# Graph layer with experts, one core: the gate's first product in float32r halves, and the choice of expert moved into its batches

## What was changed

The gate's W1 is split into two float32r halves, and so are the turned rows; each of the 16 steps of a batch is three products with them in place of one in float32. `Wg`, padded with zeros to 32 columns for each block of hidden units, becomes the stationary operand of the logits; four blocks of hidden units write the partition groups 0, 32, 64 and 96 of one bank. The logits are copied out by ScalarE, and a product with `pick`, which has ones where the four groups meet, turns them to rows by node and adds the groups. Softmax, choice, ranks and scatters of a batch follow while the next one is computed. The bias and five of the eight blocks of Wd are loaded during the first batches; `choose` becomes `plan`, which loads the other three, splits all eight and works out where the experts' rows begin. The new sbuf tensors that outlive the gate are allocated from the right side. Lines that are removed are not shown.

```diff
+STAGE = 5
+HALF = LB * P // 2
+H_CHUNKS = 12
+GROUP_C = 4
+
+
+def gate(nc, keep, x1, rows, W1, b1, Wg, bg, bd, Wd, order):
...
+        wg = s.sb("n_wg", [P, HC, D])
+        h = s.sb("n_h", [P, H_CHUNKS, HALF])
+        lT = s.sb("n_lT", [P, 2, HALF])
...
+        x_high, x_low = (s.sb(f"n_x_{n}", [P, 2, KC, LB * P], F32R) for n in ("high", "low"))
...
+        pick = s.sb("n_pick", [P, EXP])
...
+            sp.wait_ge(consts, n_consts)
+            for dst, a in ((keep.stage[:, 0].rearrange("p (k h) -> p k h", k=KC), W1.rearrange("(k p) h -> p k h", p=P)),
+                           (wg[:, :, 0:EXP], Wg.rearrange("(c p) e -> p c e", p=P)),
+                           (b1r[:], b1.rearrange("(c p) -> c p", p=P)), (bgb[:], bg.partition_broadcast(P))):
+                sp.dma_start(dst, a).then_inc(loaded, 16)
+            for b in range(batches):
+
+                after(sp, stored, 16 * b)
+                sp.dma_start(both[:, :, 1, :], x1[batch(b), :].rearrange("(t p) c -> p t c", p=P)).then_inc(x1_loaded, 16)
+                if b == 0:
+                    sp.dma_start(keep.bd[:], bd.rearrange("e c -> (e c)").partition_broadcast(P)).then_inc(keep.wd_loaded, 16)
+                    sp.wait_ge(x_low_ready, 1)
+                    for c in range(STAGE):
+                        sp.dma_start(keep.stage[:, c].rearrange("p (e o) -> p e o", o=C),
+                                     Wd[:, c * P:(c + 1) * P, :].rearrange("e p o -> p e o")).then_inc(keep.wd_loaded, 16)
+                sp.wait_ge(xn_ready, b + 1)
+                sp.dma_start(rows_flat[batch(b), :].rearrange("(t p) c -> p t c", p=P),
                              both[:].rearrange("p t two c -> p t (two c)")).then_inc(stored, 16)
             sp.wait_ge(stored, 16 * batches)
+            sp.wait_ge(keep.wd_loaded, 16 * (STAGE + 1))
 
+            nc.gpsimd.memset(blank[:], float(N)).then_inc(consts, 1)
...
+            for r in range(GROUP_C):
+                k = slice(r * D, (r + 1) * D)
+                pool.wait_ge(consts, n_consts - GROUP_C + r)
+                nc.gpsimd.tensor_copy(pick[k, :], keep.ident[k, r * D:r * D + EXP]).then_inc(consts, 1)
             pool.dma_start(order.rearrange("(p r) two -> p r two", p=P), blank[:]).then_inc(blanked, 16)
             pool.wait_ge(blanked, 16)
+            for b in range(batches):
+                pool.wait_ge(placed, b + 1)
+                for t in range(b * LB, (b + 1) * LB):
+                    m = LAST if t == TILES - 1 else P
+                    nc.gpsimd.indirect_dma_start(order, bass.IndirectOffsetOnAxis(ap=keep.where[0:m, t:t + 1], axis=0),
+                                                 keep.entry[0:m, t, :], None).then_inc(scattered, 16)
+            pool.wait_ge(scattered, 16 * TILES)
 
...
+            def square(b):
+                act.wait_ge(xc_ready, b + 1)
+
+                after(act, xn_turned, b)
+                after(act, stored, 16 * b)
                 nc.scalar.activation(both[:, :, 0, :], xc[:], ACT.Square).then_inc(squared, 1)
 
+            def root(b):
+                act.wait_ge(var_ready, b + 1)
                 nc.scalar.activation(sd[:], var[:], ACT.Sqrt).then_inc(sd_ready, 1)
 
+            def high(b):
+                act.wait_ge(xn_turned, b + 1)
+
+                after(act, h_summed, 2 * HC * (b - 1))
+                for k in range(KC):
+                    nc.scalar.copy(x_high[:, b % 2, k, :].rearrange("p (t n) -> p t n", n=P),
+                                   turned[:, :, k, :]).then_inc(x_high_ready, 1)
+
+            def copy_logits(b, q):
+                n = 2 * b + q
+                act.wait_ge(lg_summed, 2 * (n + 1))
+                after(act, tok_ready, b)
+                nc.scalar.copy(lT[:, q, :], lg[:, 0:HALF]).then_inc(lT_ready, 1)
+
+            def exponent(b):
+                act.wait_ge(shifted, b + 1)
+                nc.scalar.activation(prob[:], lgt[:], ACT.Exp).then_inc(exps, 1)
+
+            act.wait_ge(loaded, 64)
+            nc.scalar.copy(keep.w1_high[:], keep.stage[:, 0].rearrange("p (k h) -> p k h", k=KC)).then_inc(x_high_ready, 1)
+            act.wait_ge(b1_turned, 1)
+            square(0)
+            root(0)
+            high(0)
+            act.wait_ge(keep.b1_ready, 1)
+            for b in range(batches):
+                for q in range(2):
+                    for c in range(HC):
+                        m = step_of(b, q, c)
+                        act.wait_ge(h_summed, m + 1)
+
+                        after(act, lg_summed, (m - H_CHUNKS) // GROUP_C + 1)
+                        nc.scalar.activation(h[:, m % H_CHUNKS, :], hp[:, m % 2, 0:HALF], ACT.Gelu,
                                              bias=keep.b1T[:, c:c + 1]).then_inc(h_ready, 1)
+                        if b and (q, c) == (0, 2):
+                            copy_logits(b - 1, 1)
+                        if (q, c) == (1, 2):
+                            copy_logits(b, 0)
+                        if b + 1 < batches and (q, c) == (0, 6):
+                            square(b + 1)
+                        if b + 1 < batches and (q, c) == (1, 0):
+                            root(b + 1)
+                        if b and (q, c) == (1, 3):
+                            exponent(b - 1)
+                        if b + 1 < batches and (q, c) == (1, 6):
+                            high(b + 1)
+            copy_logits(batches - 1, 1)
+            exponent(batches - 1)
...
+            def low(b):
+                v.wait_ge(x_high_ready, KC * (b + 1) + 1)
+                for k in range(KC):
+                    nc.vector.tensor_tensor(x_low[:, b % 2, k, :].rearrange("p (t n) -> p t n", n=P), turned[:, :, k, :],
+                                            x_high[:, b % 2, k, :].bitcast(F32).rearrange("p (t n) -> p t n", n=P),
+                                            ALU.subtract).then_inc(x_low_ready, 1)
+
+            shape = [P, LB, EXP]
+
+            def per_tile(a):
+                return a[:].rearrange("p (t o) -> p t o", o=1).broadcast_to(shape)
+
+            def per_expert(a):
+                return a[:].rearrange("p (o e) -> p o e", o=1).broadcast_to(shape)
+
+            def select(b):
+                v.wait_ge(tok_ready, b + 1)
+                step(nc.vector.tensor_tensor(lgt[:], tok, per_expert(bgb), ALU.add))
+                step(nc.vector.tensor_reduce(a1[:], lgt[:], AX_X, ALU.max))
+                nc.vector.tensor_tensor(lgt[:], lgt[:], per_tile(a1), ALU.subtract).then_inc(shifted, 1)
+                v.wait_ge(exps, b + 1)
+                step(nc.vector.tensor_reduce(a1[:], prob[:], AX_X, ALU.add))
+                step(nc.vector.reciprocal(a1[:], a1[:]))
+                step(nc.vector.tensor_tensor(prob[:], prob[:], per_tile(a1), ALU.mult))
+                step(nc.vector.tensor_reduce(a1[:], prob[:], AX_X, ALU.max))
+                step.mark(nc.vector.tensor_copy(keep.entry[:, tiles(b), 1], a1[:]))
+                step(nc.vector.tensor_tensor(score[:], prob[:], per_tile(a1), ALU.is_ge))
+                step(nc.vector.tensor_tensor(score[:], score[:], per_expert(first), ALU.mult))
+                step(nc.vector.tensor_reduce(a2[:], score[:], AX_X, ALU.max))
+                if b < batches - 1:
+                    nc.vector.tensor_tensor(sel[:], score[:], per_tile(a2), ALU.is_equal).then_inc(sel_ready, 1)
+                else:
+                    step(nc.vector.tensor_tensor(sel[:], score[:], per_tile(a2), ALU.is_equal))
+                    nc.vector.tensor_scalar(sel[:, LB - 1, :], sel[:, LB - 1, :], valid[:], None, ALU.mult).then_inc(sel_ready, 1)
+
+            def place(b):
+                v.wait_ge(counted, b + 1)
+                step(nc.vector.tensor_tensor(score[:], ranks, per_expert(keep.ends), ALU.add))
+                step.mark(nc.vector.tensor_tensor(keep.ends[:], keep.ends[:], totals, ALU.add))
+                step(nc.vector.tensor_tensor(score[:], score[:], sel[:], ALU.mult))
+                step(nc.vector.tensor_reduce(a2[:], score[:], AX_X, ALU.add))
+                nc.vector.tensor_copy(keep.where[:, tiles(b)], a2[:]).then_inc(placed, 1)
+
+            centre(0)
+            v.wait_ge(x_high_ready, 1)
+            nc.vector.tensor_tensor(keep.w1_low[:], keep.stage[:, 0].rearrange("p (k h) -> p k h", k=KC),
+                                    keep.w1_high[:].bitcast(F32), ALU.subtract).then_inc(x_low_ready, 1)
+            normalise(0)
+            low(0)
+            v.wait_ge(consts, n_consts)
+            for b in range(batches):
+                if b + 1 < batches:
+                    after(v, xn_turned, b + 1)
+                    centre(b + 1)
+                    normalise(b + 1)
+                if b:
+                    select(b - 1)
+                if b + 1 < batches:
+                    low(b + 1)
+                if b:
+                    place(b - 1)
+            select(batches - 1)
+            place(batches - 1)
...
+            def inner(b, q, c):
```

(204 more changed lines are left out.)

170 lines of the change are left out of this document (28 added, 142 removed).

## What the kernel has to compute

```python
xn = layernorm(x)                                  # x: 6250 x 256
x = x + relu(segment_sum(h_all[src, rel] * weight1, dst)) + mix(xn)
x = x + ffn(layernorm(x))
# ffn, with 8 experts:
H = gelu(xf @ W1 + b1)                             # 256 -> 1024, exact gelu
probs = softmax(H @ Wg + bg, axis=-1)              # 8 logits for each node
assign = argmax(probs, axis=-1)
for e in range(8):
    y = H @ Wd[e] + bd[e]                          # 1024 -> 256
    out = out + where(assign == e, probs[:, e] * y, 0)
```

## Baseline

| quantity | before |
|---|---|
| median of three runs | 3641.8 us |
| the profiled execution's own time | 3643.43 us |
| span of the profile | 3641.8 us |
| TensorE busy | 3211.9 us, 88% |
| VectorE busy | 1903.4 us, 52% |
| ScalarE busy | 836.1 us, 23% |
| GpSimd busy | 1717.2 us, 47% |
| mean granted TensorE clock | 0.926 of full speed |
| first instruction of `gate` | at 2812.0 us |
| `gate`: first product with W1, last gate product's end | at 2841.5 us, at about 3129.2 us |
| first work of TensorE in `experts` | at 3250.7 us |

### Profiler output for the unedited kernel

How to read it: one execution, slowest core, us unless ns; L and a number is a source line. 1 busy time by engine, 2 the same in 40 slices (tenths; PEclk the granted TensorE clock), 3 DMA queues, 4 the chain that set the end, 5 groups by cost and what they waited for, 6 DMA issues and landing times. The chain is left out here.

```text
span 3641.8 us, 61672 instructions
## 1 busy us (share of the span) xinstructions
PE 3211.9 (88%) x20613; PEld 2660.3 (73%) x20613; DVE 1903.4 (52%) x4218; ACT 836.1 (23%) x1676; POOL 1717.2 (47%) x1864
## 2 busy tenths in 40 slices
PE   4999999958888888789999999999998899428997
PEld 3888888835555555589999999999997566227876
DVE  5444444457777777656555555555553433313433
ACT  2222222200000000012222222222221333214443
POOL 0000000037777777567777777777775000352332
PEclk8999999979999999869999999999998899669999
DMA  3445444433333333234434433434334221321220
GB/s 129 204 189 210 186 207 197 194 118 104 104 104 104 104 105 104 77 93 116 116 112 117 115 114 116 116 113 116 112 115 110 81 71 51 102 49 52 60 61 29
DMA packets 146992, 416.82 MB, mean 114 GB/s; under 512 B 41810, under 2 KB 75082, under 8 KB 140514
## 3 DMA queue, kind: packets, MB, share of 16 engines
q0 software_dynamic: 86432, 233.63, 22.4%
q1 hardware_dynamic: 60482, 182.22, 13.0%
HBM read 261.09 MB, written 155.57 MB: 114 GB/s over the span
## 5 line engine op out<-in xcount | busy, mean ns | idle before, releaser
L499 POOL DMA_INDIRECT g_queries_rows<-table,k_idxT x980 | 932.8, 952 | 337.1 <-issue 290.5
L499 POOL DMA_INDIRECT g_keys_rows<-table,k_idxT x588 | 562.4, 956 | 253.2 <-issue 174.6
L437 PE MATMUL r_acc<-r_w_high,r_xT 128*128 128x512 f32 x1960 | 537.5, 393 | 11.4 <-DVE r_xT L390 11.4
L535 PE MATMUL g_queries_sum<-g_queries_hot,g_queries_rows 128*128 128x64 f32 x3920 | 485.7, 278 | 22.8 <-DMA g_queries_rows<-table,k_idxT 19.6
L535 PEld LDWEIGHTS g_queries_sum<-g_queries_hot,g_queries_rows 128*128 128x128 f32 x3920 | 470.1, 196 | 28.9 <-issue 17.7
L852 ACT COPY q_fT<-q_turned 128x512 f32<-128x512 f32 x441 | 255.2, 587 | 833.2 <-PE q_turned L962 833.2
L437 PEld LDWEIGHTS r_acc<-r_w_high,r_xT 128*128 128x128 f32 x1960 | 365.6, 189 | 85.8 <-issue 11.7
L974 PE MATMUL q_y<-k_mom,q_fT 128*128 128x66 f32 x3136 | 424.4, 280 | 0.0
L974 PEld LDWEIGHTS q_y<-k_mom,q_fT 128*128 128x128 f32 x3136 | 398.3, 199 | 17.3 <-issue 17.3
L535 PEld LDWEIGHTS m_turn<-g_keys_hot,g_keys_rows 128*128 128x128 f32 x2352 | 284.4, 197 | 121.2 <-DVE k_aggT L544 58.8
L535 PE MATMUL m_turn<-g_keys_hot,g_keys_rows 128*128 128x64 f32 x2352 | 304.2, 284 | 69.8 <-DMA g_keys_rows<-table,k_idxT 63.4
(11 more groups left out here) (259 smaller groups left out, 4194.2 us busy)
## 6 DMA issues: line engine op xcount, KB each, us to landing
table<-k_aggT SPq DMA_DIRECT2D x49, 2560.0 KB, 7.5
g_queries_rows<-table,k_idxT POOLq DMA_INDIRECT x980
rows<-n_both SPq DMA_DIRECT2D x7, 1792.0 KB, 6.3
g_keys_rows<-table,k_idxT POOLq DMA_INDIRECT x588
c_wd<-in_L_ffn_Wd_dram SPq DMA_DIRECT2D x8, 1024.0 KB, 8.9
x<-q_res SPq DMA_DIRECT2D x49, 128.0 KB
n_both<-x SPq DMA_DIRECT2D x7, 896.0 KB, 4.9
r_x<-in_x_dram POOLq DMA_DIRECT2D x48, 128.0 KB, 2.3
```

Of the source, the lines that this page charges most:

```text
L437: last = nc.tensor.matmul(acc[:, c % BANKS, :], xT[:, k, a, kc, :], w[:, kc, c * RPC:(c + 1) * RPC, :].rearrange("p r o -> p (r o)"), star ...
L499: self.nc.gpsimd.indirect_dma_start(self.rows[:, j, t, :], None, self.table, bass.IndirectOffsetOnAxis(ap=self.keep.idxT[:, col:col + 1], ...
L535: last = self.nc.tensor.matmul(self.sums[j][:, k * WIN:(k + 1) * WIN], self.rows[:, j, t, k * P:(k + 1) * P], self.hot[:, j, t, :], start= ...
```

## Forecast, written ahead of the run

The prediction took TensorE to bound the gate's batches, with TensorE nearly idle in the gap behind. Batches save 29 us, the gap 43, the start costs 12: 60 us less, 3582 us, range 3545 to 3622.

## Measured

Change in run time: -2.3%.

The kernel after takes 3558.1 us (median of four runs, 3554.5 to 3561.4), the one before 3641.0 (median of four, the runs beside it included). The ratio is 0.9771, with a 95% interval of 0.9759 to 0.9783: 83 us less. The prediction had 3582, 60 us less, in a range of 3545 to 3622.

A forecast was written before the change was run, and what follows sets the result against it.

The forecast's parts named there:

- TensorE bounds the gate before and after: In the gate, 2841.5 to 3129.2 us: TensorE has no idle time and sets the pace, 288 us, 41 a batch.
- The first layer gets 57 us cheaper, from 27.7 to 19.6 us a batch: Gate's first layer: six float32r products of 448 columns take 1.22 us a step, 19.6 a batch instead of 27.7.
- The logits fall from 12.8 to 4.5 us a batch, since partition groups run side by side: Gate's logits: 32 instructions a batch in four partition groups, about 0.15 us each, 4.5 us a batch instead of 12.8.
- Turning back and counting add 4 us: In each gate batch: turning logits back to rows and counting add perhaps 4 us.
- In-order waits of ScalarE, which has other work between its gelus, hold TensorE up for 4 us in every batch: Gate batches: ScalarE waits in line for root, exponential and splitting between gelus, holding TensorE up about 4 us more.
- A batch goes from 41 to 37 us, 29 us less in seven: Gate batches, all terms together: 41 us becomes 37 a batch, 29 us less in all.
- The gap shrinks by 43 us, to 78: Between gate and experts: last choice and seven scatters 29, three weight blocks 33, way to TensorE 16; 78 for 121.5 us.
- The start costs 12 us, the wait of the second batch's rows behind the weights included: Gate's start: constants before loads, splitting W1 and rows, 5 MB of weights before the second batch's load; 12 us more.
- The way to be slower, groups one after the other and every wait in full: Gate batches: serial groups and every ScalarE and VectorE wait give some 55 us against 41, about 3709 us; slower: 0.05.

## Looking back

### Why the time fell by 83 us, and where the prediction was off

The main cause is double, and each half was shown by undoing one piece of the changed kernel. TensorE bounds the gate's batches, and the logits' products cost it less when four of them write the four partition groups: put into one group, they took 3.12 us for eight instructions instead of 0.88, and the kernel took 3612.3 us instead of 3558.1. And the 49 scatters stood on the path behind the gate: with all of them kept to the end of the changed gate it took 3612.5 us. Leaving 42 of them out of the kernel before, with nothing done about the weights, took it from 3640.5 to 3598.7 us. Two smaller pieces are the first layer's float32r halves (3579.0 us without them) and the early load of five blocks of weights (3567.4 us without it). The four losses, 54, 54, 21 and 9 us, add up to 138, more than the 83 gained. The rest goes against what the change adds. On TensorE that is turning the logits back (1.5 us a batch) and counting (3.2 us), 28 us in the six batches that hold them; the last batch's two stand behind its logits, where they took 9.3 us at a granted clock of 0.50. Then come 7 us before the first product. No run took these out alone, and the pieces need not add up.

Point by point, as the prediction had it:

- **TensorE bounds the gate before and after: right.** It was busy in 41.3 of 41.3 us of a batch before and in 34.2 of 35.0 after.
- **The first layer gets 57 us cheaper, from 27.7 to 19.6 us a batch: this term was mis-sized.** The 27.7 came from the group's busy time, 194.0 us in seven batches, over its 448 instructions, 0.433 us each. Busy time holds the modelled end of each last product, and instructions followed each other at 0.375 us, not 0.433: 24.0 us a batch. The float32r steps came as forecast, 1.21 us against 1.22. The gain is 4.6 us a batch, 32 in all. Going back to float32 cost 21 us: the batches grew by 24.5 us, as the slower steps cover some 7 us of waits, and the rest of the difference lies outside them.
- **The logits fall from 12.8 to 4.5 us a batch, since partition groups run side by side: right.** It became 3.5, four groups at 0.88 us. The Trainium skill (TensorE: Matmul & The Clock Gate, "Packing small matmuls — row/col tiling") says that matmuls at different 32-column positions run at once, and has 2.38 times for three of them; here four gave 3.12/0.88 = 3.5 times, which agrees with the rule. With all four in one group the logits cost 12.5 us a batch, no less than the old form.
- **Turning back and counting add 4 us: about right,** 1.5 + 3.2 = 4.7 us.
- **In-order waits of ScalarE, which has other work between its gelus, hold TensorE up for 4 us in every batch: this step failed for the steady batches.** TensorE idled for 0.8 us in one of them. The step's two buffers for products, and the places of turning, counting and logits in the program, fit that; no run took them apart. The mechanism did strike in the first batch, once and for 7.1 us. The rows of the second batch landed late, so VectorE centred them late, so ScalarE squared them late, and the gelu behind the square in its program came late too:

```profile
2862.77 2.02 DVE L1330 TENSOR_TENSOR n_both<-n_both,n_tp 128x1792 f32<-128x1792 f32 x1 [13.79 <-DMA n_both<-x]
2869.14 1.70 ACT L1262 ACTIVATE n_both<-n_xc 128x1792 f32<-128x1792 f32 x1 [6.60 <-DVE n_xc L1335]
2871.42 1.11 PE L1435 MATMUL n_hp<-n_x_high,k_w_high 128*128 128x448 f32 x2 [7.12 <-ACT n_h L1301]
```

With no weights loaded in the gate the longest such wait was 0.9 us.

- **A batch goes from 41 to 37 us, 29 us less in seven: this sum does not follow from its terms, and two misses cancelled by luck.** The terms (8.1 off for the first layer, 8.3 off for the logits, 4 on for turning and counting, 4 on for waits) make 41 - 16.4 + 8 = 32.6 us, not 37. The batch became 34.6, and the seven batches lost 39.6 us. The first layer's gain was put 3.5 us too high and the cost of waits 3.2 us too high, which leaves the sum of the terms almost where it was. With the sizes measured (4.6 and 9.3 off, 4.7 and 0.8 on) the sum is 32.9 from 41.3; the other 1.7 us a batch are not laid to a cause. TensorE's idle time does not hold them. The seven batches ran at a mean granted clock of 0.92 against 0.95 before, so the gain is not the clock's either.
- **The gap shrinks by 43 us, to 78: right, it became 73.4.** The last batch's choice and its scatters took 31.2 us (29 forecast), the block with three blocks of weights 26.5 (33 forecast), and the way to the first expert product 15.7 (16 forecast). The scatters were the first limit and the weights the second: with 42 scatters left out of the kernel before and its weights untouched, the gap went from 121.5 to 82.3 us, and the experts' block started 1.2 us after the last block of weights was split.
- **The start costs 12 us, the wait of the second batch's rows behind the weights included: right in kind, too small.** It was 7 us before the first product, and 9 in the first batch, which took 41.6 us and 32.5 with no weights loaded in it. The 9 are inside the 39.6 of the batches.
- **The way to be slower, groups one after the other and every wait in full: it did not come.** The groups one after the other alone left the kernel still 0.7% faster than before.

By stretches of the two profiles, 82.2 us less where 60 were forecast, the 22 us are 10.6 from the batches, 5.1 from the gap, 5.0 from the stretch before the first product and 1.5 outside.

### What to carry to other kernels

Price a matmul by the distance between its starts, not by busy time over count; the two differed by 15% here and turned a gain of 32 us into a forecast of 57. Products with a small output (8 logits) are cheap with the small operand stationary and in different partition groups (3.5 us a batch here), and no cheaper than the old form in one group (12.5 against 12.8). Add up the terms of a forecast once more before trusting its sum. When a serial stretch has two limits side by side, as scatters and weights here, look at the time of the second before counting what moving the first will bring, and look for what an early load delays: five blocks of weights saved 17 us behind the gate and cost 9 at its start.

### What the runs showed beyond that

GpSimd's indirect DMAs stretched when they started while VectorE ran an operation with two inputs in SBUF; one already under way when such an operation began kept its 0.97 us. In the kernel before, the long gaps between scatters stand beside the splits of the weights, and the others are 1.27 us apart but for two near the start (timeline):

```profile
3153.29 0.96 POOL L1386 DMA_INDIRECT order<-c_entry,c_where  x1 [0.30 <-issue]
3153.78 2.27 DVE L1420 TENSOR_TENSOR k_w_low<-c_w,k_w_high 128x2048 fp32r<-128x2048 f32 x1
3154.55 6.75 POOL L1386 DMA_INDIRECT order<-c_entry,c_where  x1 [0.30 <-issue]
3155.98 4.47 DVE L1423 TENSOR_TENSOR k_wd_low<-c_wd,k_wd_high 128x2048 fp32r<-128x2048 f32 x2
3161.60 0.96 POOL L1386 DMA_INDIRECT order<-c_entry,c_where  x1 [0.30 <-issue]
```

The same in a batch of the kernel after, where only the third VectorE operation has both inputs in SBUF (the first reads PSUM, the second is a reduction of one input):

```profile
2928.71 0.97 POOL L1251 DMA_INDIRECT order<-k_entry,k_where  x1 [0.30 <-issue]
2929.03 2.02 DVE L1330 TENSOR_TENSOR n_both<-n_both,n_tp 128x1792 f32<-128x1792 f32 x1 [2.82 <-PE n_tp L1418]
2929.98 0.97 POOL L1251 DMA_INDIRECT order<-k_entry,k_where  x1 [0.30 <-issue]
2931.09 2.02 DVE L1333 TENSOR_REDUCE n_total<-n_both 128x7 f32<-128x1792 f32 x1
2931.26 0.97 POOL L1251 DMA_INDIRECT order<-k_entry,k_where  x1 [0.30 <-issue]
...
2933.51 2.03 DVE L1335 TENSOR_TENSOR n_xc<-n_both,n_total 128x1792 f32<-128x1792 f32 x1
2933.81 2.57 POOL L1251 DMA_INDIRECT order<-k_entry,k_where  x1 [0.30 <-issue]
```

From the first to the last start, 49 scatters took 76.1 us beside the splits in the kernel before, and 61.2 us with VectorE idle, in the run that keeps them all to the end of the gate: 15 us of the old gap go with this. The Trainium skill (SBUF — State Buffer, "Who interferes with whom") says that a VectorE instruction with two SBUF inputs contends with a GpSimd instruction that reads SBUF, and the traces agree, for scatters that start while the VectorE instruction runs. That it is the cause was not tried by itself: the loads of the weights run in the same stretch, though the scatters between the splits keep their 1.27 us while these loads are under way.
